# Reciprocals of the softmax sums moved to the head of a step, gates moved two exponents forward, three of four closing rounds moved into the draining steps

### Which function is being tuned?

```python
x = L0_attn_x                                             # (8, 512, 128)
x = _layernorm(x + _L0_attn_ref(x, Qw, Kw, Vw))
x = _layernorm(x + _L0_ffn_ref(x, ...))                   # the closing norm

# inside _L0_ffn_ref, DEPTH = 6, HEADS = 16, WINDOW = 32
for i in range(DEPTH):
    x = attn_layer(shift_tokens(x), Wqkv[i], ...) + x     # softmax over 64 slots per query
    x = ffn_layer(shift_tokens(x), ..., W1[i], ...) + x   # a * gelu(gate) @ W2
...
attn = jax.nn.softmax(sim, -1)
return a * jax.nn.gelu(gate, approximate=False) @ W2 + b2
```

### What does the change do?

It does three things. The reciprocal of tile t-3's sums leaves `normalise` and stands at the head of VectorE's step, ahead of the maxima. In odd steps ScalarE computes two exponents ahead of the gates, where it computed four; one exponent follows the gates as before, and five instead of three come later. The closing rounds become a function `close(i)`: rounds 0, 1 and 2 stand at the end of draining steps 1, 2 and 3 on each of the four engines, unrolled, and round 3 at the end. The closing rounds have their own variance and rstd tiles.

```diff
             for j in range(NT):
                 step("drain", j, DEPTH * B, parts(DEPTH * B * 2 + j // 2), None)
+                if j:
+                    close(j - 1)
             for i in range(2, 5):
                 finish(DEPTH * B + i // 2, i % 2, parts(DEPTH * B * 2 + i))
+            close(3)
...
# GpSimd
+            def close(i):
                 pool.wait_ge(varf_done, i + 1)
-                pool.tensor_tensor(rstd[:, :], var[:, :], consts[:, 0:2 * NT], ALU.pow).then_inc(powf_done, 1)
+                pool.tensor_tensor(rstdf[:, :], varf[:, :], consts[:, 0:2 * NT], ALU.pow).then_inc(powf_done, 1)
...
# TensorE
+            def close(i):
+                for par in range(2):
+                    pe.wait_ge(xf_ready, i * 4 + par * 2 + 2)
+                    if i and par == 0:
+                        pe.wait_ge(rf_done, i * 2)
+                    for j in range(NT):
+                        mm = nc.tensor.transpose(bank[par][:, j * P:(j + 1) * P], xf[:, par, j * P:(j + 1) * P], idn[:, :])
+                    mm.then_inc(tf_done, 1)
...
# ScalarE
                 if has[2]:
-                    exponents(at[2], t - 2, 0, range(4) if gated else range(PAIRS))
+                    exponents(at[2], t - 2, 0, range(2) if gated else range(PAIRS))
                 if gated:
                     for c in range(FC):
                         gate(f, c)
                 if gated and has[2]:
-                    exponents(at[2], t - 2, 0, range(4, 5))
+                    exponents(at[2], t - 2, 0, range(2, 3))
...
                 if gated and has[2]:
-                    exponents(at[2], t - 2, 0, range(5, PAIRS))
+                    exponents(at[2], t - 2, 0, range(3, PAIRS))
...
+            def close(i):
+                act.wait_ge(x_ready, last_read(i))
+                if i:
+                    act.wait_ge(tf_done, i * 2)
                 for par in range(2):
                     at = i * (2 * SKEW) + par * SKEW
+                    act.activation(xf[0:HALF, par, :], xs_all[0:HALF, at:at + N], ACT.Copy).then_inc(xf_ready, 1)
+                    act.activation(xf[HALF:P, par, :], xs_all[HALF:P, at + 1:at + 1 + N], ACT.Copy).then_inc(xf_ready, 1)
...
# VectorE
-            def normalise(j, t, first):
+            def invert_sums(j, t):
                 dve.wait_ge(exp_done, t * 2 + 2)
                 dve.reciprocal(rs[:, j % 2, :, :], rs[:, j % 2, :, :]).then_inc(inv_done, 1)
+
+            def normalise(j, t, first):
                 dve.wait_ge(inv_done, t + 1)
                 dve.wait_ge(pv_done, t + 1)
...
+                if has[3]:
+                    invert_sums(at[3], t - 3)
                 if has[2]:
                     maxima(at[2], t - 2)
...
+            def close(i):
                 for par in range(2):
                     dve.wait_ge(tf_done, i * 2 + par + 1)
+                    if i and par == 0:
+                        dve.wait_ge(yf_done, i * (2 * NT))
+                    dve.tensor_tensor(yf[:, par, :], bank[par][:, :], x1[:, ...], ALU.add).then_inc(rf_done, 1)
                 dve.wait_ge(rf_done, i * 2 + 2)
...
```

More of the change, by code:

```diff
@@ L128, in build @@
         mv = sb("mv", [P, 2 * NT, 2])
-        var = sb("var", [P, 2 * NT])
-        rstd = sb("rstd", [P, 2 * NT])
+        var = sb("var", [P, NT])
+        rstd = sb("rstd", [P, NT])
+        varf = sb("varf", [P, 2 * NT])
+        rstdf = sb("rstdf", [P, 2 * NT])
         rstd_hi = sb("rstd_hi", [P, 2], F32R)
@@ L285, in sequence_steps, with pipeline @@
                 step("loop", j, g, [True] * 3, role)
-        def pipeline(eng, step, finish, swaps):
+        def pipeline(eng, step, finish, swaps, close):
             for g in range(3):
@@ L310, in pipeline, with last_read @@
                 step("drain", j, DEPTH * B, parts(DEPTH * B * 2 + j // 2), None)
+                if j:
+                    close(j - 1)
             for i in range(2, 5):
                 finish(DEPTH * B + i // 2, i % 2, parts(DEPTH * B * 2 + i))
+            close(3)
+        def last_read(i):
+            return B * 4 + (DEPTH - 1) * PARTS * 2 + (i + 1) * 8
         def first_steps(eng, step):
@@ L588, in _ @@
             split_x(0, 0, 0)
-            pipeline(pool, attention_step, finish, True)
-            with pool.Fori(0, B // 2) as i:
+            def close(i):
                 pool.wait_ge(varf_done, i + 1)
-                pool.tensor_tensor(rstd[:, :], var[:, :], consts[:, 0:2 * NT], ALU.pow).then_inc(powf_done, 1)
+                pool.tensor_tensor(rstdf[:, :], varf[:, :], consts[:, 0:2 * NT], ALU.pow).then_inc(powf_done, 1)
+            pipeline(pool, attention_step, finish, True, close)
         @block.tensor
@@ L907, in _ @@
                     attention_step("drain", k % NT, k, i, int(k % NT == 2), parts(i))
+                    if k % NT:
+                        close(k % NT - 1)
             for i in range(DEPTH * PARTS + 2, DEPTH * PARTS + 5):
                 finish(i, parts(i))
[L912 to L920, removed]
+            close(3)
         @block.scalar
@@ L1089, in finish @@
                         gate(g * 2 + h - 4, c)
-            pipeline(act, attention_step, finish, True)
-            act.wait_ge(x_ready, B * 4 + DEPTH * PARTS * 2)
-            with act.Fori(0, B // 2) as i:
+            def close(i):
+                act.wait_ge(x_ready, last_read(i))
+                if i:
+                    act.wait_ge(tf_done, i * 2)
                 for par in range(2):
                     at = i * (2 * SKEW) + par * SKEW
[L1097 to L1100, removed]
+                    act.activation(xf[0:HALF, par, :], xs_all[0:HALF, at:at + N], ACT.Copy).then_inc(xf_ready, 1)
+                    act.activation(xf[HALF:P, par, :], xs_all[HALF:P, at + 1:at + 1 + N], ACT.Copy).then_inc(xf_ready, 1)
+            pipeline(act, attention_step, finish, True, close)
         @block.vector
@@ L1338, in finish @@
                 ffn_tail(False, f, centre_at, fed)
-            pipeline(dve, attention_step, finish, False)
-            with dve.Fori(0, B // 2) as i:
+            def close(i):
                 for par in range(2):
                     dve.wait_ge(tf_done, i * 2 + par + 1)
-                    dve.tensor_tensor(yf[:, par, :], bank[par][:, :], x1[:, bass.ds(i * (2 * N) + par * N, N)], ALU.add)\
+                    if i and par == 0:
+                        dve.wait_ge(yf_done, i * (2 * NT))
+                    dve.tensor_tensor(yf[:, par, :], bank[par][:, :], x1[:, i * (2 * N) + par * N:i * (2 * N) + (par + 1) * N], ALU.add)\
                         .then_inc(rf_done, 1)
@@ L1352, in _ @@
                     dve.wait_ge(stf_done, i * (2 * NT) + k + 1)
-                    apart(dve)
                     dve.bn_aggr(mv[:, k, :], st[:, k, :]).then_inc(agf_done, 1)
                 dve.wait_ge(agf_done, i * (2 * NT) + 2 * NT)
-                dve.tensor_scalar(var[:, :], mv[:, :, 1], EPS, None, ALU.add).then_inc(varf_done, 1)
+                dve.tensor_scalar(varf[:, :], mv[:, :, 1], EPS, None, ALU.add).then_inc(varf_done, 1)
                 dve.wait_ge(powf_done, i + 1)
                 for k in range(2 * NT):
[L1359 to L1362, removed]
+                    dve.tensor_scalar(x1[:, i * (2 * N) + k * P:i * (2 * N) + (k + 1) * P], yf[:, k // NT, k % NT * P:(k % NT + 1) * P],
+                                      mv[:, k, 0:1], rstdf[:, k:k + 1], ALU.subtract, ALU.mult).then_inc(yf_done, 1)
+            pipeline(dve, attention_step, finish, False, close)
 GROUPS0 = ((3,), (2, 0), (1,))
```

### Where does the old version spend its time?

The page is one execution under the profiler, slowest core; times in us unless marked ns, Lnnn a source line. Parts: engine busy times, 40 slices in busy tenths (PEclk is TensorE's granted clock), DMA queues, the critical chain, the costliest instruction groups (busy, mean ns, idle before and its releaser), DMA issues.

```text
span 3349.9 us, 179799 instructions
## 1 busy us (share of the span) xinstructions
PE 3048.5 (91%) x71952; PEld 2473.2 (74%) x71952; DVE 2816.5 (84%) x5988; ACT 2748.1 (82%) x8799; POOL 2253.8 (67%) x2481
## 2 busy tenths in 40 slices
PE   6798999999999999999999999999999999999984
PEld 4477777777777777777777777777777777777773
DVE  4687888888888888888888888888888888888874
ACT  4487888888888888888888888888888888888882
POOL 2376666767767776767776676776677676767661
PEclk9899999999999999999999999999999999999996
DMA  2021111122111222111222211121221122211110
GB/s 88 10 60 50 47 47 47 54 58 69 52 47 47 54 54 72 51 49 47 54 54 68 54 50 47 47 60 50 67 55 47 47 54 53 69 50 52 47 49 26
DMA packets 112922, 175.90 MB, mean 53 GB/s; under 512 B 27280, under 2 KB 33680, under 8 KB 112784
## 3 DMA queue, kind: packets, MB, share of 16 engines
q1 hardware_dynamic: 112784, 174.41, 19.3%
HBM read 21.22 MB, written 2.10 MB: 7 GB/s over the span
## 4 chain that ended last, share of the span: by engine, by line
PE 66%; issue 14%; DVE 7%; ACT 7%; POOL 5%; DMA 0%; DVEq 0%; POOLq 0%; ACTq 0%; SPq 0%
PE pt L722 10%; PE pu L697 9%; PE ps L686 8%; PE px L762 7%; PE pu L699 6%; PE pu L698 6%; PE px L782 5%; PE px L722 4%; PE px L805 4%; ACT pr L998 3%; PE ps L679 3%; DVE o L1217 3%; DVE tmp L1172 2%; ACT gl L1016 1%; POOL rt L571 1%
## 5 line engine op out<-in xcount | busy, mean ns | idle before, releaser
L581 POOL TENSOR_TENSOR rt<-rt,rn 128x512 f32<-128x512 f32 x768 | 777.3, 1043 | 272.2 <-DVE rn L1202 272.2
L998 ACT ACTIVATE pr<-ps,mx 128x64 f32<-128x64 f32 x3072 | 916.6, 341 | 1.9 <-DVE mx L1208 0.8
L998 ACT ACTIVATION_READ_ACCUMULATOR pr<-ps,mx 128x1 f32 x3072 | 722.5, 235 | 0.0
L1171 DVE TENSOR_TENSOR rt<-pu,tab 128x512 f32<-128x512 f32 x768 | 526.1, 685 | 164.2 <-ACT sq L988 163.9
L571 POOL TENSOR_TENSOR rt<-rt,tmp 128x512 f32<-128x512 f32 x384 | 502.1, 1329 | 159.7 <-DVE tmp L1172 150.9
L697 PE MATMUL pu<-w_hi,x_lo 128*128 128x512 f32 x1152 | 525.7, 456 | 17.5 <-POOL x_lo L508 12.9
L1172 DVE TENSOR_TENSOR tmp<-pu,tab 128x512 f32<-128x512 f32 x768 | 522.9, 681 | 0.0
L558 POOL TENSOR_TENSOR rt<-rt,tmp 128x512 f32<-128x512 f32 x384 | 480.2, 1271 | 10.4 <-DVE tmp L1172 10.4
L988 ACT ACTIVATE sq<-pu 128x512 f32<-128x512 f32 x768 | 446.7, 597 | 46.1 <-PE pu L699 24.5
L1179 DVE TENSOR_REDUCE ss<-sq 128x16 f32<-128x1024 f32 x384 | 465.5, 1212 | 3.0
L699 PE MATMUL pu<-w_hi,x_hi 128*128 128x512 f32 x1152 | 457.8, 397 | 0.0
(11 more groups left out here) (150 smaller groups left out, 6932.3 us busy)
## 6 DMA issues: line engine op xcount, KB each, us to landing
vw<-v SPq DMA_DIRECT2D x768, 64.0 KB, 2.0
vw<-v SPq DMA_DIRECT2D x384, 128.0 KB, 2.3
vwx<-v SPq DMA_DIRECT2D x384, 128.0 KB, 2.4
w_in<-wqkv SPq DMA_DIRECT2D x20, 512.0 KB, 3.8
wo_s<-wo SPq DMA_DIRECT2D x6, 512.0 KB, 3.5
w_s<-w SPq DMA_DIRECT2D x7, 341.0 KB, 4.5
out<-x SPq DMA_DIRECT2D x8, 256.0 KB, 2.3
w_b<-w SPq DMA_DIRECT2D x6, 192.5 KB, 2.4
```

The lines of the kernel that those rows point to most:

```text
L581: pool.tensor_tensor(r, r, per_head(rn[:, j % 2, c, :]), ALU.mult).then_inc(norm_done, 1)
L998: e = act.activation(pr[:, j % 2, c, par, :], ps[:, par, c * SLOTS:(c + 1) * SLOTS], ACT.Exp, bias=mx[:, j % 2, par, c:c + 1], accum_out=r ...
L1171: dve.tensor_tensor(heads8(r), heads8(u), table(k, j), ALU.mult)
```

### How fast was the old version?

| what | value |
|---|---|
| time, median of 3 runs | 3352.34 us (3350.36 to 3353.83) |
| the profiled execution: its own time, and its span | 3351.66 us, 3349.9 us |
| busy: PE, DVE, ACT, POOL | 91%, 84%, 82%, 67% of the span |
| chain that ended last, by engine | PE 66%, issue 14%, DVE 7%, ACT 7%, POOL 5% |
| granted TensorE clock, mean | 0.984 |
| reciprocal, line 1212 | 192 times, 242 ns |
| exponents, line 998 | 3072 times, 341 ns; in a run of them, starts 0.29 us apart |

### What was expected?

The prediction took a cycle through TensorE, VectorE and ScalarE, not one full engine, to bound the kernel. From 3352.3 us it took 36 for the steady steps and 11 net for the end, giving 3305 us, range 3286 to 3334.

### Did it help?

Change in run time: -1.1%.

| what | before | after |
|---|---|---|
| time, median | 3353.09 us (3350.36 to 3356.14) | 3316.78 us (3315.15 to 3318.06) |
| ratio | | 0.9894, 95% interval 0.9879 to 0.9908 |
| span of the profiled execution | 3349.9 us | 3313.4 us |

The account below looks back on a forecast made before the run.

Parts of the forecast that it names:

- the steady steps: Even and odd steps of the stream together: 0.46 us for two steps, 43 us over some 94 pairs, cut to 36.
- the end: Closing rounds moved into the draining steps: three of 8.44 us leave the end, 25 us, 14 given back, net 11.
- The reciprocal hides at the head of the step: On VectorE in even steps, the reciprocal moved to the head falls into the wait for ScalarE's squares.
- Even steps 0.28 us shorter: With the reciprocal gone from ahead of it, VectorE's normalised output and what hangs on it come 0.28 us earlier.
- Odd steps 0.18 us shorter through the gates: Two exponents fewer ahead of the gates bring the output some 0.8 us earlier, but ScalarE's run leaves only about 0.18 us.
- The way to a slower kernel: ScalarE idles 0.15 us per pair for turned keys, reciprocal unhidden, rounds block the drain: 3366 us; slower by over 0.2%, chance 0.04.

### Why was the prediction right in direction and too high in size?

3305 us were forecast, with a range of 3286 to 3334, and 3316.8 were measured, from 3353.1. The direction and the order of the parts held; one term of the sum, the steady steps, had about twice its true size, and a second, the end, missed in the other direction.

**The main cause of the gain** is idle time taken away in two places: the reciprocal's removal from in front of the normalised output (alone 17.3 us, 3351.5 to 3334.3 us), and three closing rounds done in the drain (alone 16.2 us, to 3335.3 us). The gates' move, which puts two of the exponents that stood ahead of them behind them, brings nothing measurable (alone 3351.9 us). All three together give 34.7 us against the same runs of the kernel before.

**The reciprocal hides at the head of the step: right.** It was forecast to fall into VectorE's wait for the squares, and it does: behind the maxima VectorE still waits 0.66 us for them. TensorE's wait at the end of even steps fell by 0.28 us, in one kind of even step from 0.56 to 0.28 and in the other from 0.72 to 0.44.

**Even steps 0.28 us shorter: the mechanism right, but the odd step takes part of it back.** The forecast left the odd step out of this term. From one step's score masks to the next step's, the two kinds of even step took 15.46 and 15.59 us before and take 15.15 and 15.31 after: 0.29 us less on the mean. But the odd steps behind them grew from 16.65 and 16.67 us to 16.84 and 16.72, by 0.12 on the mean, since TensorE's scores take longer behind the shortened wait (1.76 us for the burst behind a wait of 0.28 us, where it was 1.57 behind 0.56 us). Net, two steps took 32.18 us and take 32.01.

**Odd steps 0.18 us shorter through the gates: wrong, and this is the step that failed.** The forecast said that ScalarE's run would end where it did, and still counted 0.18 us; it gave no working for that. The only room in its rows is the 0.24 us between the end of ScalarE's copy of qT (2033.97), the last thing that the next masks need, and these masks (2034.21). That is no slack but the hand-off from ScalarE to TensorE: after the change the copy ends at 1987.65 and the masks start at 1987.89, again 0.24 us later, and TensorE is now seen waiting for it. So the odd step was bound by ScalarE before the change, with 13.87 us from its copy of the turned output (oT) to the masks, and has 13.87 us after it (13.89 with the reciprocal moved alone). Moving two exponents from ahead of the gates to behind them leaves ScalarE's sum as it is; VectorE's wait for the gates fell from 1.28 to 0.68 us, and TensorE's wait for the last exponents rose to 0.9 us. When two of ScalarE's sixteen exponents were left out of the odd steps of the changed kernel, the time fell by 51.3 us to 3265.4 us, which shows that ScalarE's run sets them.

In the sum this is the term of the steady steps: 36 us were forecast from 0.46 us for two steps, cut down from 43 for the steps at layer borders. Two steps give 0.17 us, and from tile 8 to tile 188 the traces show 18.6. The borders did not take from that, they added: at three of five borders one step a little behind them is about 0.76 us shorter.

**The end, net 11 us: the mechanism right, the price too high.** Three rounds of 8.44 us were to be saved, 25 us, and behind the stream's last update 25.6 us went (40.4 to 14.8). 14 us were to be given back in the drain, and 8.5 were (47.91 to 56.45 us). The first of the three rounds gave back 5.4 us, since it brought waits of its own along (12.70 us from the o of tile 190 to VectorE's product xg, where it was 7.34). The other two gave back about 3 us together, so it is there that the idle time hid more than was counted. A part came from TensorE's clock, which the forecast left out: the last down product ran at a granted clock of 1.00 and took 1.56 us, where it had run at 0.50 and taken 2.93. This goes with the moved rounds: with the rounds moved alone it took 1.57 us, and with the reciprocal or the gates moved alone 2.93.

**The way to a slower kernel** (ScalarE reaches the turned keys too early and idles 0.15 us for each pair of steps) did not occur: in the odd steps ScalarE goes from the one exponent at 1980.60 to the copy of kT at 1980.91 without a wait.

### What carries over to other kernels?

When an engine's wait shrinks and the time stays, look at which engine's unbroken run reaches from one hand-off to the next: reordering inside that run buys nothing, and only work taken out of it does. A short gap between the end of the last releaser and the start of the waiting engine can be the hand-off and not slack. Here it was 0.24 us behind ScalarE's copy of qT in both kernels, 0.15 us behind the last exponent and 0.11 us behind VectorE's output; the same pair of instructions where the wait is seen tells which it is. In this kernel a next gain in the odd steps is to be looked for on ScalarE, whose run holds two table loads of 1.28 us beside sixteen exponents. No run here takes a table load away.

The row of one of them, ScalarE's timeline in an odd step of the kernel after:

```profile
1976.80 1.28 ACT L1029 ACT_TABLE_LOAD   x1
```

The Trainium skill's page "ScalarE: Activation LUTs", section "What ACT_TABLE_LOAD costs", gives about 1283 ns for a load; the trace agrees (1.28 us).

### What was not expected of the hardware?

**Behind a shorter wait the next burst of small matmuls was slower.** TensorE's scores are 128 small matmuls with 128 weight loads. In the odd steps they took 1.5 us from the first score to the next turn where TensorE had waited 0.56 to 0.74 us at the head of the step, and longer where it had waited less. TensorE's timeline of the kernel after behind a head wait of 0.28 us, and then that of the kernel before behind one of 0.72 us (behind 0.56 us it took 1.57 us as well):

```profile
1971.58 1.76 PE L696 MATMUL ps<-kT,qT 64*32 64x64 f32 x128
1973.27 0.71 PE L732 MATMUL pt<-idn,o 64*128 64x64 f32 x16
```

```profile
2018.09 1.57 PE L686 MATMUL ps<-kT,qT 64*32 64x64 f32 x128
```

The same relation holds in a stretch of 160 us (1700 to 1860) of the two kernels and the four experiments: waits of 0.26 to 0.30 us go with 1.66 to 1.69 us from scores to turn, 0.44 or 0.45 us with 1.55 to 1.57, and 0.56 to 0.74 us with 1.49 to 1.52. A head wait of 0.94 us in the kernel before and one of 0.95 us with the closing rounds moved alone stand outside it, with 1.62 and 1.61. At the head of the even steps it is another matter: with the reciprocal alone TensorE waits 0.35 us there, and the burst takes 1.48 to 1.52 us. But there it waits another 0.30 us ahead of the masks, so the sum of the two waits is again above 0.56.

The burst is not slower throughout. The kernel has no wait inside it, and its first 60 matmuls start at the same distances in all these cases. In the burst of 1.69 us at 1778.46 in the kernel after, two pauses of 0.09 and 0.12 us follow at matmuls 67 and 117; the one of 1.50 us at 1790.94 in the kernel before has a single one of 0.07 us, at matmul 102. An explanation is that during a wait instructions are read ahead, and that this burst uses them up faster than they come. The Trainium skill says on the page "Advanced Engine Details and Errata", section "Sequencer and Instruction Queues", that engine instructions are pushed into a queue where they wait for their semaphores, and that others can be read and queued while a control instruction executes. That would fit these rows; no run here takes away the wait or the instructions alone, so the cause stays open.

**The clock fell at the head of the drain in two kernels with the moved gates.** Their exponents end later there, and TensorE waited 1.88 us (after) and 1.90 us (gates alone) for them, against 1.28 to 1.29 in the other four, one of which, the changed kernel with two exponents left out, has the moved gates too. Busy time by stretch (the columns are PE, PEld, DVE, ACT and POOL busy, granted clock, DMA share, GB/s), of the kernel after:

```profile
3212.00:3218.00 6.00, 4.01 (x151) 2.90 (x149) 5.90 (x5) 5.69 (x24) 6.00 (x6) 0.88 0.04 10
3218.00:3224.00 6.00, 5.65 (x42) 4.57 (x31) 4.21 (x12) 3.50 (x17) 4.97 (x7) 0.55 0.46 117
3224.00:3230.00 6.00, 5.45 (x179) 4.78 (x178) 3.00 (x7) 3.78 (x19) 1.55 (x3) 1.00 0.06 14
```

In the same place the kernel with the reciprocal alone has:

```profile
3220.00:3226.00 6.00, 4.35 (x155) 2.88 (x154) 5.90 (x6) 5.45 (x22) 6.00 (x6) 1.00 0.06 14
3226.00:3232.00 6.00, 5.18 (x55) 4.64 (x54) 5.50 (x16) 3.85 (x18) 4.96 (x7) 1.00 0.47 124
```

A clock near 0.5 is the lower of the two levels, 1.2 GHz. It lasted some microseconds and goes with the 3.2 us lost between tiles 188 and 190.

The same happens at the layer borders inside the stream. Counting the head of the drain with them, the kernel after waits 1.54 to 1.88 us for exponents eleven times, and the clock fell within 3 us behind five of these waits; with the gates alone it is seven of eleven. Behind the waits of 1.28 to 1.30 us it fell in none of six in the kernel before, one of six with the reciprocal alone, two of six with the closing rounds alone and three of six in the changed kernel with two exponents left out. So a longer wait goes with more falls, and it does not settle whether one comes. Over whole runs the mean granted clock was 0.980 to 0.982 in the ten with the gates alone, and 0.982 to 0.985 in the thirteen of the kernel before. One such fall in the kernel with the gates alone, behind a wait of 1.57 us at 1808.95:

```profile
1811.00:1814.00 3.00, 3.00 (x127) 2.70 (x113) 2.53 (x7) 1.15 (x2) 1.97 (x3) 0.50 0.38 100
```

**A small operation of VectorE is slow at the end of each layer, in every kernel.** One of the Newton steps that turn the squares into inverse norms runs 192 times, with a median of 0.18 us. Six times it took 2.28 to 2.30 us, always in the last step of a layer, the sixth right ahead of the drain. In the kernel after, with the operation of GpSimd that runs beside it:

```profile
3215.26 2.37 POOL L495 TENSOR_TENSOR w_lo<-w_in,w_hi 128x1024 fp32r<-128x1024 f32 x1
...
3215.38 2.29 DVE L1209 TENSOR_SCALAR rn<-ss 128x32 int32<-128x32 int32 x1
```

GpSimd splits weights there. In all 36 cases in the six kernels VectorE's operation ends 0.03 to 0.05 us behind the end of this one of GpSimd. No run takes GpSimd's operation away, so that it holds VectorE up is not shown by itself. It was the same before and after, and plays no part in the difference.
